# Self attention: order of mask products, and idle products between pairs of heads

## The edit

The three mask products of a pair are issued right behind its score products, ahead of the first turn instead of behind it. From pair 2 on, four idle products (identity by mask, 128 rows by 256 columns, bf16) stand between the wait for the exponentials of pair k - 2 and the first score product; they write a bank that the scores of the same pair then start afresh.

```diff
@@ -1361,6 +1361,7 @@
                     pe.wait_ge(ak_ready, 3 * (k + 1))
                 if k >= 2:
                     pe.wait_ge(aexp_ready, 8 * (k - 1))
+                    idle(A_BANKS[k % 2][0], 4)
                 for e, t, part, start in ((0, 0, aqh, True), (1, 1, aqh, True), (0, 0, aql, False), (0, 1, aqh, True), (1, 1, aql, False), (1, 0, aqh, False), (0, 1, aql, False), (1, 0, aql, False)):
                     slot = slice(32 * (r + e), 32 * (r + e) + 32)
                     w = P * (t + 1)
@@ -1403,10 +1404,9 @@
             for k in range(AH // 2 + 3):
                 if k < AH // 2:
                     a_dots(k)
+                    a_masks(k)
                 if 2 <= k < AH // 2 + 2:
                     a_turn(2 * k - 4)
-                if k < AH // 2:
-                    a_masks(k)
                 if k == 0:
                     projected(S[1], awk1_sb, 1)
                     projected(ACC, awk2_sb, 1)
```

## The program it belongs to

```python
s1 = jnp.einsum('bhqd,bhkd->bhqk', q, k1) * SCALE        # 16 heads of 16 columns, 256 tokens
s2 = jnp.einsum('bhqd,bhkd->bhqk', q, k2) * SCALE
s1 = jnp.where(causal[None, None], s1, MIN_VAL)
s2 = jnp.where(causal[None, None], s2, MIN_VAL)
attn_exp = jax.nn.softmax(s1, axis=-1)
attn_noise = jax.nn.softmax(s2, axis=-1)
attn = attn_exp - lam * attn_noise
denom = jnp.maximum(jnp.sum(jnp.abs(attn), axis=-1, keepdims=True), 1e-06)
out = jnp.einsum('bhqk,bhkd->bhqd', attn / denom, v)
```

## Where the time went without the edit

| | before |
|---|---|
| median of 3 runs | 522.81 us (521.44 to 522.98) |
| profiled execution, its own time | 521.67 us |
| span of its trace | 519.9 us |
| mean granted TensorE clock | 0.976 |
| TensorE busy | 494.7 us (95%) |
| VectorE busy | 351.6 us (68%) |
| ScalarE busy | 289.6 us (56%) |
| GpSimd busy | 322.7 us (62%) |

### One profiled run, no edit

The page is one execution under the profiler, slowest core; times in us unless marked ns, Lnnn a source line. Parts: engine busy times, 40 slices in busy tenths (PEclk is TensorE's granted clock), DMA queues, the critical chain, the costliest instruction groups (busy, mean ns, idle before and its releaser), DMA issues.

```text
span 519.9 us, 7216 instructions
## 1 busy us (share of the span) xinstructions
PE 494.7 (95%) x2560; PEld 324.3 (62%) x2560; DVE 351.6 (68%) x579; ACT 289.6 (56%) x496; POOL 322.7 (62%) x213
## 2 busy tenths in 40 slices
PE   7999999999999999999999999999997786999997
PEld 5777765646555555464465555655575443789996
DVE  3588885877857878857978732424445998427886
ACT  3768734534468746378766363535647985143552
POOL 2532626887888999979999979666794220002551
PEclk9999999999999999999999999999999578999999
DMA  6222002000000000000000461000192000015200
GB/s 222 82 81 82 1 1 94 0 0 2 0 2 0 2 0 1 0 0 2 2 0 1 163 261 63 0 2 0 40 363 85 0 1 1 1 57 171 82 23 20
DMA packets 16251, 24.79 MB, mean 48 GB/s; under 512 B 1622, under 2 KB 12504, under 8 KB 15832
## 3 DMA queue, kind: packets, MB, share of 16 engines
q1 hardware_dynamic: 16216, 24.34, 13.6%
HBM read 24.01 MB, written 0.33 MB: 47 GB/s over the span
## 4 chain that ended last, share of the span: by engine, by line
PE 83%; DVE 6%; ACT 4%; DMA 4%; issue 1%; SPq 0%; POOL 0%; DVEq 0%; ACTq 0%
PE ACC L1247 22%; PE S L1236 13%; PE S L1237 11%; PE ACC L1481 6%; PE S L1448 6%; PE MX L1133 5%; PE S L1174 3%; PE S L1186 3%; PE MX L1151 3%; DMA w_sb<-w_dram 3%; PE MX L1400 2%; ACT ex L694 2%; DVE mpart L820 1%; PE S L1102 1%; DMA wq_sb<-wq_dram 1%
## 5 line engine op out<-in xcount | busy, mean ns | idle before, releaser
L452 POOL TENSOR_TENSOR sum_p<-sum_p,probs 128x512 f32<-128x512 f32 (+1 forms) x123 | 220.1, 1789 | 42.6 <-ACT probs L603 28.8
L603 ACT ACTIVATE probs<-S 128x1024 f32<-128x1024 f32 x128 | 128.8, 1026 | 119.6 <-PE S L1237 108.0
L1247 PE MATMUL ACC<-probs,V 128*64 128x512 f32 x512 | 118.2, 600 | 0.0
L1236 PE MATMUL S<-Q,K 128*128 128x512 f32 x256 | 106.5, 416 | 0.5 <-ACT probs L603 0.4
L1237 PE MATMUL S<-Q,K 65*128 65x512 f32 x256 | 101.3, 396 | 0.0
L826 DVE TENSOR_REDUCE mpart<-MX 128x1 f32<-128x512 f32 x108 | 74.4, 691 | 27.7 <-PE MX L1133 27.2
L1236 PEld LDWEIGHTS S<-Q,K 128*128 128x128 f32 x256 | 48.4, 189 | 40.7 <-issue 25.1
L1247 PEld LDWEIGHTS ACC<-probs,V 128*64 128x64 f32 x512 | 33.3, 136 | 62.6 <-issue 50.9
L872 DVE TENSOR_TENSOR ACC<-ACC,probs 128x512 f32<-128x512 f32 x65 | 45.0, 693 | 31.4 <-ACT probs L603 31.2
L820 DVE TENSOR_REDUCE mpart<-MX 128x2 f32<-128x1024 f32 x40 | 48.9, 1222 | 21.0 <-PE MX L1151 19.9
L494 POOL TENSOR_TENSOR w2hl<-w_sb,w2hl 128x256 fp32r<-128x256 f32 x32 | 23.5, 739 | 52.2 <-ACT w2hl L519 41.5
(11 more groups left out here) (212 smaller groups left out, 888.2 us busy)
## 6 DMA issues: line engine op xcount, KB each, us to landing
w_sb<-w_dram SPq DMA_DIRECT2D x2, 4096.0 KB, 14.0
raw<-ctxT_dram SPq DMA_DIRECT2D x8, 512.0 KB, 3.6
spread<-cw_scratch SPq DMA_DIRECT2D x32, 128.0 KB, 3.0
sw_sb<-sw_dram SPq DMA_DIRECT2D x2, 1024.0 KB, 14.2
wq_sb<-wq_dram SPq DMA_DIRECT2D x1, 1024.0 KB, 6.7
wo_sb<-wo_dram SPq DMA_DIRECT2D x1, 1024.0 KB, 5.0
awk_sb<-awk_dram SPq DMA_DIRECT2D x2, 512.0 KB, 5.1
awq_sb<-awq_dram SPq DMA_DIRECT2D x1, 512.0 KB, 3.7
```

The lines of the kernel that those rows point to most:

```text
L452: nc.gpsimd.tensor_tensor(total[:, cols], total[:, cols], probs[:, T % RING, cols], op=ALU.add).then_inc(psum_added, 1)
L603: nc.scalar.activation(probs[:, T % RING], S[T % 2].rearrange("p u q -> p (u q)"), ACT.Exp, scale=XSCALE).then_inc(probs_ready, 1)
L1236: mm(S[T % 2][:, half, :], K1[g % 2][:, keys], Q1[g % 2][:, cols], start=True, stop=False)
L1247: last = mm(ACC[HD * b:HD * b + HD, 0, :], V[:, t, g * HD:g * HD + HD], probs[:, T % RING, b * 512:b * 512 + 512], start=(t == 0), stop=(t ...
```

## Forecast, written ahead of the run

The prediction took VectorE to bound the stage, with its end hanging on TensorE as well. It summed 1.2 us gained, 1.2 lost and 1.0 gained to about 1 us faster: 521.8 us, range 519.4 to 524.6.

## Measured

New time over old: 1.0068, so slower.

| | before | after |
|---|---|---|
| median of 11 runs | 522.53 us (520.95 to 523.04) | 526.14 us (523.79 to 528.44) |
| ratio after / before | | 1.0068, 95% interval 1.0047 to 1.0090 |
| profiled execution, its own time | 521.67 us | 524.56 us |
| span of its trace | 519.9 us | 522.8 us |
| mean granted clock | 0.976 | 0.977 |

The changed kernel is slower by 3.6 us in the medians, by 2.9 us in the two profiled executions. Nearly all of the traces' difference lies in the stage of the change: from the first score product of pair 1 to the start of the last output products it took 442.09 - 399.89 = 42.20 us before and 445.01 - 400.08 = 44.93 us after, 2.73 us more.

What follows compares the result with a forecast made beforehand.

Steps and rivals of the forecast that it cites:

- VectorE bounds the stage: Stage from about 400 to 442 us: VectorE busy 3.93 of 4.00 us from 408 to 412, so earlier masks earn nothing.
- The four idle products cost about 0.5 us at the high clock and 1.0 us at the low one: In front of the scores in each of six pairs; estimated from nine products that took 1.15 us.
- bring the first output products about 2 us later: Pairs 3 and 4, where the clock is low already, reach the first output products about 2 us later.
- VectorE then waits about 1.2 us longer: At the first output products, VectorE's wait grows about 1.2 us; counted as 1.2 us lost.
- denser work holds the clock: From the first output products on, the clock, back at 1.00 from 420 to 424 us, should be held.
- a later group of outputs on the closing chain saves 1.2 us: Two later groups of outputs save 1.2 us each; only the last, on the closing chain, is counted.
- waits and turns 1 us more: From the first output products on, the held clock saves about 1 us of waits and slower turns.
- The named way to the other side: Clock still falls between pairs, idle products and later turns make TensorE bound every pair: about 525 us; slower had chance 0.22.

## Review

### Why the prediction was wrong

The change costs time because its two halves, the earlier masks and the idle products, together make TensorE's round per pair of heads (from the second turn of one pair to that of the next) longer than VectorE's. At the low clock (granted 0.50, 1.2 GHz) the round is 5.59 us, against 4.76 us on VectorE: 0.85 us are the idle products, and 0.66 us are idle time that the masks had filled while ScalarE copied the first turn out of PSUM. The two low-clock rounds and the products that follow them make VectorE wait 0.36 and 3.07 us for masks, where it had waited 0.66 and 0.41 us before; with 0.37 us of slower turns at the end this is the 2.73 us by which the stage, from the first score product of pair 1 to the start of the last output products, grew in the trace. GpSimd had no part in it that the trace shows: VectorE's groups of four differences took 1.41 us in the changed kernel as before.

That it takes both halves is shown. With the masks moved alone the low-clock round was 4.73 us, the stage 42.47 us long and the kernel 1.0013 times as long as before (0.9992 to 1.0034); with the idle products alone 4.81 us, 42.36 us and 1.0000 times (0.9984 to 1.0016); with both 5.59 us, 44.93 us and 1.0068 times (1.0047 to 1.0090). Before the change the stage was 42.20 us long. With masks and idle products both early, but the idle products in the copy's gap and GpSimd's splits kept off VectorE's differences, the kernel was 1.0006 times as long (0.9985 to 1.0027).

Part of the mechanism stays open. With the masks moved alone the clock's first low stretch lasted about 17 us, as with both, so the idle products' part in the loss is seen at the same clock. With the idle products alone it lasted about 7 us, and the clock was back at 1.00 ahead of the first output products, as it was with the idle products in the copy's gap and GpSimd kept off. Whether the shorter round or the earlier return of the clock kept these kernels from losing time was not separated.

Forecast were about 1 us less, measured 3.6 us more. Point by point:

- VectorE bounds the stage, so earlier masks earn nothing in pairs 2 to 4. That held: the masks moved alone changed nothing that was measured.
- The four idle products cost about 0.5 us at the high clock and 1.0 us at the low one. That held: from their start to the first score product it took 0.53 us at the high clock (425.81 to 426.34) and 0.99 us at the low one (407.58 to 408.57), of which 0.85 us lie on the chain of waits.
- The idle products, the emptied gap and the later turn bring the first output products about 2 us later. That held: they started 18.88 us behind the scores of pair 1 instead of 16.72, 2.16 us later.
- VectorE then waits about 1.2 us longer. This term was mis-sized: the waits in front of pairs 4 and 5 grew from 0.66 to 3.43 us, by 2.8 us. The first outputs (2.71 us), the idle products of pair 5 (0.97 us) and the first of its scores all ran at the low clock.
- From the output products on, denser work holds the clock, so that a later group of outputs on the closing chain saves 1.2 us, and waits and turns 1 us more. This is the step that failed. The clock was held from 424 to 436 us, and the second of the four groups of outputs took 1.49 us instead of 2.78; but VectorE had not waited there for more than 0.41 us. Behind pair 7 no scores, masks or idle products follow, TensorE was busy for 2.07 us of 4, the mean granted clock from 436 to 440 us was 0.61, and the third group took 2.77 us as before. The fourth and last had nothing to save: it ran at the high clock already (1.50 us before, 1.49 after). So of the 2.2 us that were counted here, 0.41 us came, the wait in front of pair 7, and 0.37 us were lost behind it. Even with twelve idle products, when the clock was high from about 409 to 436 us, the kernel was 1.0018 times as long as before (0.9990 to 1.0046): there the clock bought nothing, as VectorE was the bound.
- The named way to the other side was a clock that still falls, TensorE as the bound of every pair, and about 525 us. The time came near, the way did not: VectorE waited in front of pairs 4 and 5 only, behind rounds at the low clock, and for no mask of pairs 6 and 7.

The medians differ by 3.6 us, the first pair of traces by 2.9 us. In a second trace of the changed kernel the stage had the same rounds and the same wait (3.13 us), and its closing chain, from the last outputs to the next layer norm, ran at the low clock, 1.9 us longer. The Trainium skill, "TensorE: Matmul & The Clock Gate", section "What's actually happening", says that the clock gate goes by how busy TensorE has been recently, in a window that runs freely and does not start anew with a kernel. Two runs of one kernel whose last outputs took 1.49 and 2.77 us fit that. How often the closing chain falls low was not traced; two of the changed kernel's 11 runs had the mean clock of the second trace (0.968 and 0.969, against 0.968) and took 528.44 and 528.08 us.

### What to carry to other kernels

Write each engine's round per iteration as a sum, at the clock that the trace grants, and compare it with the bound's round: work on the second engine is free up to the difference and can cost time beyond it, so two harmless edits can be harmful together (4.73 and 4.81 us against 4.76 cost nothing that was measured, 5.59 us did). Work that stands between two steps with a hand-over through another engine is filling a gap; whoever moves it away pays for the gap as soon as that engine has no slack left. Before buying a higher clock with idle products, look whether the engine with the clock ends any wait there, and whether the products reach the stretch at the stage's end that does hang on it.

### What the runs showed of the hardware that was not expected

- With masks early and idle products in the copy's gap, two of VectorE's groups of four differences, with two SBUF inputs each, took 2.40 and 2.16 us instead of 1.41 where a pair of GpSimd subtractions (1.59 and 1.47 us) ran beside them. With the masks moved alone one such group took 2.37 us. VectorE's maxima, which read PSUM, took 1.29 us beside such a pair as without. Where the pair began only 0.34 us before a group's end, as once in the changed kernel, the group kept its 1.41 us and the pair took 1.60 instead of 1.41 us. Where a mask on TensorE releases GpSimd, moving the mask thus cost VectorE up to 1.7 us in a trace.
- Of the changed kernel's two traces, the same sixteen last products took 1.49 us in one and 2.77 us in the other.
- With the idle products alone the first low stretch of the granted clock lasted about 7 us in the trace, and TensorE worked without a pause from 408.5 to 415.7 us. In the kernel before, with the masks moved alone and with both, it lasted about 17 us, and TensorE paused for 0.55 to 0.67 us in rounds of that stretch. That the pauses are the reason was not tested. In the timed runs the mean clock with the idle products alone was 0.978 to 0.986 and before the change 0.969 to 0.979, while the times did not differ (ratio 1.0000).
